# Feed-forward as two phases of Strassen block products beside an attention layer, on eight cores

**Trace summary.** The page is one execution under the profiler, slowest core; times in us unless marked ns, Lnnn a source line. Parts: engine busy times, 40 slices in busy tenths (PEclk is TensorE's granted clock), DMA queues, the critical chain, the costliest instruction groups (busy, mean ns, idle before and its releaser), DMA issues.

```text
span 3237.8 us, 40010 instructions; the slowest of 8 cores (3217.8 to 3237.8 us)
## 1 busy us (share of the span) xinstructions
PE 3073.0 (95%) x13623; PEld 1438.9 (44%) x13824; DVE 1308.2 (40%) x1900; ACT 784.0 (24%) x1696; POOL 126.0 (4%) x193
## 2 busy tenths in 40 slices
PE   4689999999999999998899999999999999999997
PEld 2334444444444444443444444444444444444443
DVE  3444444444444433331334333443343334333433
ACT  3322222222222211111222222222222222222222
POOL 2200000000000000010000000000000000000000
PEclk8799999999999999999999999999999999999999
DMA  5213333333333100143232134213322332143101
GB/s 189 85 69 102 95 100 101 105 104 98 104 104 100 58 27 27 40 116 93 79 104 78 47 124 143 69 36 118 117 86 71 104 105 88 69 130 105 62 17 52
DMA packets 103827, 284.97 MB, mean 88 GB/s; under 512 B 9056, under 2 KB 41824, under 8 KB 94416
## 3 DMA queue, kind: packets, MB, share of 16 engines
q1 hardware_dynamic: 82320, 184.59, 18.6%
q0 software_dynamic: 21312, 97.80, 9.3%
HBM read 225.53 MB, written 56.62 MB: 87 GB/s over the span
## 4 chain that ended last, share of the span: by engine, by line
PE 83%; DVE 6%; ACT 5%; issue 4%; DMA 2%; DVEq 0%; ACTq 0%; POOL 0%; another core or an unknown queue 0%; SPq 0%; POOLq 0%
PE pb L309 7%; PE pb L313 7%; PE pb L311 7%; PE pb L332 6%; PE pb L398 6%; PE pb L333 6%; PE pb L397 6%; PE pb L331 6%; PE pb L396 6%; PE pb L426 3%; PE pb L427 3%; DVE k_e L627 3%; PE pb L425 3%; PE pb L383 3%; PE pb L384 3%
## 5 line engine op out<-in xcount | busy, mean ns | idle before, releaser
L549 DVE SCALAR_TENSOR_TENSOR f_acc<-pb,f_acc 128x512 f32<-128x512 f32 x512 | 343.7, 689 | 199.0 <-PE pb L333 198.6
L332 PE MATMUL pb<-f_w2l,f_h1h 128*128 128x512 bf16 x1024 | 389.8, 381 | 3.6 <-issue 0.4
L309 PE MATMUL pb<-f_xnh,f_w1h 128*128 128x512 bf16 x1024 | 389.7, 381 | 3.5 <-DVE f_xnl L509 3.5
L311 PE MATMUL pb<-f_xnl,f_w1h 128*128 128x512 bf16 x1024 | 389.6, 380 | 0.0
L313 PE MATMUL pb<-f_xnh,f_w1l 128*128 128x512 bf16 x1024 | 389.4, 380 | 0.0
L333 PE MATMUL pb<-f_w2h,f_h1l 128*128 128x512 bf16 x1023 | 389.3, 381 | 0.0
L627 DVE RECIPROCAL k_e<-k_e 128x512 f32<-128x512 f32 x64 | 214.6, 3353 | 417.2 <-ACT k_e L725 417.2
L331 PE MATMUL pb<-f_w2h,f_h1h 128*128 128x512 bf16 x961 | 365.7, 381 | 17.2 <-DVE f_acc L549 17.1
L536 DVE SCALAR_TENSOR_TENSOR f_h1l<-f_h1f,f_h1h 128x512 bf16<-128x512 f32 x128 | 88.6, 692 | 564.4 <-ACT f_h1h L725 564.4
L725 ACT ACTIVATE f_h1f<-pb,r_b1f 128x512 f32<-128x512 f32 x128 | 87.9, 687 | 881.2 <-PE pb L313 874.9
L398 PE MATMUL pb<-w_wvh,a_xal 128*128 128x512 bf16 x511 | 193.7, 379 | 0.6
(11 more groups left out here) (142 smaller groups left out, 3819.5 us busy)
## 6 DMA issues: line engine op xcount, KB each, us to landing
f_w1f<-w_l SPq DMA_DIRECT2D x16, 1024.0 KB, 7.2
f_w2f<-w_l SPq DMA_DIRECT2D x16, 1024.0 KB, 5.1
w_wvh<-wv_hi SPq DMA_DIRECT2D x32, 512.0 KB, 7.9
w_wvl<-wv_lo SPq DMA_DIRECT2D x32, 512.0 KB, 9.5
w_wgh<-wg_hi SPq DMA_DIRECT2D x32, 512.0 KB, 10.1
w_wgl<-wg_lo SPq DMA_DIRECT2D x32, 512.0 KB, 11.8
w_woh<-wo_hi SPq DMA_DIRECT2D x32, 512.0 KB, 8.9
w_wol<-wo_lo SPq DMA_DIRECT2D x32, 512.0 KB, 11.3
```

Of the source, the lines that this page charges most:

```text
L309: te.matmul(bank[:], w1h[:, co:co + 128], xnh[:, tsl, k, :], start=(k == 0), stop=False)
L311: te.matmul(bank[:], w1h[:, co:co + 128], xnl[:, tsl, k, :], start=False, stop=False)
L332: te.matmul(rbank(n)[:], hh, w2l[:, wsl], start=False, stop=False)
L549: v.scalar_tensor_tensor(out=acc[j][:, dsl], in0=rbank(n)[:], scalar=1.0, in1=acc[j][:, dsl], op0=ALU.mult, op1=ALU.add).then_inc(s_rotfre ...
```

**Starting point.**

- time, median of 3 runs: 3253.63 us (3240.51, 3253.63, 3494.43)
- time of the profiled execution: 3239.33 us, span 3237.8 us on core 6
- TensorE (PE) busy: 3073.0 us, 95% of the span
- weight loads (PEld): 1438.9 us, 44%
- VectorE (DVE): 1308.2 us, 40%
- ScalarE (ACT): 784.0 us, 24%
- GpSimd (POOL): 126.0 us, 4%
- mean granted TensorE clock: 0.985 of full speed on core 6
- chain of waits, by engine: PE 83%, DVE 6%, ACT 5%, issue 4%, DMA 2%

**Reference program.**

```python
# x: (8, 2048, 1024); w1: (1024, 4096); w2: (4096, 1024); float32
xn = layernorm(x)                                   # eps 1e-5, no weights
def ffn(x, w1, b1, w2, b2):
    h = relu(einsum('bsd,dw->bsw', x, w1) + b1)     # 2048 x 4096 for each sequence
    return einsum('bsw,wd->bsd', h, w2) + b2
x = x + gated_linear_attention(xn, Wq, Wk, Wv, Wg, Wgk1, Wgk2, bgk2, Wo, g_norm_weight) \
      + ffn(xn, w1, b1, w2, b2)
```

**Patch.** Each layer's product is cut into 2x2 blocks and made by Strassen's method (in the form with shared sums) from 7 block products in place of 8. The first layer runs as phase A over 32 quads, a quad being 2 x 128 hidden columns and 2 x 512 tokens: 7 products of 12 matmuls each, 2688 matmuls of 128x512 where `f1` had 3072. The second layer runs as phase B over 64 units of 7 products of 6 matmuls: 2688 where `f2` had 3072. The shared sums of the products are kept in the same PSUM banks: ScalarE or VectorE copies a bank out between two products, and the next product goes on adding to it. The sums of blocks that are operands are made in float32 on VectorE and GpSimd, for x, for w1, for w2 and for the hidden values, and then each is split into high and low part, as each plain block is. All operands of x for one half of the tokens (4 pairs of token tiles) must be ready before that half's first product. The 14 operand pieces of a quad's hidden values (128 x 7168 bf16) are stored to DRAM from one of two buffers, and phase B loads them by units (128 x 3584 bf16) into one of four. The tiles of `acc` are loaded, and their bias added, at the turn from phase A to phase B.

```diff
@@ excerpt @@
+    quads = [(w, p) for w in range(NW) for p in range(2)]
+    NQ = len(quads)
+    A_POS = {1: 0, 2: 1, 6: 3, 5: 5, 7: 6, 4: 9, 3: 11}
+    a_order = sorted(((q, i) for q in range(NQ) for i in A_POS), key=lambda z: 7 * z[0] + A_POS[z[1]])
+    pa_no = {z: n + 1 for n, z in enumerate(a_order)}
...
+    bunits = [(g, p, jj) for g in range(NG2) for p in range(2) for jj in range(JC)]
+    B_POS = {1: 0, 2: 2, 6: 5, 5: 6, 7: 10, 4: 15, 3: 18}
+    b_order = sorted(((n, i) for n in range(NB) for i in B_POS), key=lambda z: 7 * z[0] + B_POS[z[1]])
+    pb_no = {z: n + 1 for n, z in enumerate(b_order)}
+    rows_of = lambda n: (8 * bunits[n][1] + bunits[n][2], 8 * bunits[n][1] + JC + bunits[n][2])
...
+    a_bank = lambda q, i: pb[4] if i == 2 else pb[2 + q % 2] if i in (5, 3) else pb[q % 2]
+    b_bank = lambda n, i: pb[6 + n % 2] if i == 2 else pb[3 + n % 3] if i in (5, 3) else pb[n % 3]
...
+        def a_product(q, i):
+            w, p = quads[q]
+            if i == 1 and q > 1:
+                te.wait_ge(s_r21, q - 1)
+            elif i == 2 and q > 0:
+                te.wait_ge(s_d11, q)
+            elif i == 6:
+                te.wait_ge(s_c1, q + 1)
+            elif i == 5 and q > 1:
+                te.wait_ge(s_d12, q - 1)
+            elif i == 7:
+                te.wait_ge(s_cu2, q + 1)
+            elif i == 4:
+                te.wait_ge(s_cu3, q + 1)
+            elif i == 3:
+                te.wait_ge(s_d22, q + 1)
+            if i == 1 and q < 2:
+                te.wait_ge(s_bl, 4 * JC * (p + 1))
+                te.wait_ge(s_Tl, 2 * JC * (p + 1))
+                te.wait_ge(s_Tlp, 2 * JC * (p + 1))
+            te.wait_ge(s_wl, 7 * w + W_AT[i])
+            bank = a_bank(q, i)
+            W, X = W1C[w % 2], XC[p]
+            for k in range(4):
+                te.matmul(bank[:], W[:, i - 1, 0, k, :], X[:, i - 1, 0, :, k, :],
+                          start=(i in (1, 2, 5) and k == 0), stop=False,
+                          skip_group_check=True)
+                te.matmul(bank[:], W[:, i - 1, 0, k, :], X[:, i - 1, 1, :, k, :],
+                          start=False, stop=False, skip_group_check=True)
+                last = te.matmul(bank[:], W[:, i - 1, 1, k, :], X[:, i - 1, 0, :, k, :],
+                                 start=False, stop=(k == 3), skip_group_check=True)
+            last.then_inc(s_pa, 1)
+
+        def b_product(n, i):
+            g, p, jj = bunits[n]
+
+            if i in (1, 5) and n > 2:
+                te.wait_ge(s_add, add_no[n - 3, 4 if i == 1 else 3])
+            elif i == 2 and n > 1:
+                te.wait_ge(s_add, add_no[n - 2, 2])
+            elif i in (6, 7, 4):
+                te.wait_ge(s_add, add_no[n, {6: 1, 7: 6, 4: 7}[i]])
+            elif i == 3:
+                te.wait_ge(s_add, add_no[n, 5])
+            if i == 1:
+                te.wait_ge(s_hld[n % 4], 16 * (n // 4 + 1))
+            if n % 8 == 0:
+                te.wait_ge(s_vl, 7 * (2 * g + 1) + W_AT[i])
+            bank = b_bank(n, i)
+            for z in range(2):
+                hh, hl = Hr[n % 4][:, z, 2 * (i - 1), :], Hr[n % 4][:, z, 2 * (i - 1) + 1, :]
+                W = W2C[(2 * g + z) % 4]
+                te.matmul(bank[:], hh, W[:, i - 1, 0, :], start=(i in (1, 2, 5) and z == 0), stop=False,
+                          skip_group_check=True)
+                te.matmul(bank[:], hh, W[:, i - 1, 1, :], start=False, stop=False, skip_group_check=True)
+                last = te.matmul(bank[:], hl, W[:, i - 1, 0, :], start=False, stop=(z == 1), skip_group_check=True)
+            last.then_inc(s_pb, 1)
...
+        for cp in range(JC):
+            turn(cp)
+        for n, (q, i) in enumerate(a_order):
+            a_product(q, i)
+            if n < JC:
+                turn(JC + n)
+
+        te.wait_ge(s_r21, NQ)
+        te.wait_ge(s_d12, NQ)
+        te.wait_ge(s_d11, NQ)
+        for n, i in b_order:
+            b_product(n, i)
+
 
...
+        def x_operands(cp):
+            p, jj = cp // JC, cp % JC
+            f11, f21, f12, f22 = lnf[cp % 2]
+            X = XC[p]
+
+            def lo(z, src, dst, hi):
+                v.wait_ge(s_bh, 4 * cp + z + 1)
+                v.tensor_tensor(out=dst, in0=src[:], in1=hi, op=ALU.subtract).then_inc(s_bl, 1)
+
+            lo(0, f11, flat(X[:, 0, 1, jj]), flat(X[:, 0, 0, jj]))
+            lo(1, f21, flat(X[:, 1, 1, jj]), flat(X[:, 1, 0, jj]))
+            if cp > 0:
+                v.wait_ge(s_hlst, 32 * cp)
+            lo(2, f12, hl12[:, 1, :], hl12[:, 0, :])
+
+            v.wait_ge(s_bl, 4 * cp + 1)
+            v.tensor_tensor(out=f11[:], in0=f12[:], in1=f11[:], op=ALU.subtract).then_inc(s_T, 1)
+            lo(3, f22, flat(X[:, 2, 1, jj]), flat(X[:, 2, 0, jj]))
+
+            v.wait_ge(s_T, 3 * cp + 1)
+            v.wait_ge(s_bl, 4 * cp + 3)
+            v.tensor_tensor(out=f12[:], in0=f22[:], in1=f12[:], op=ALU.subtract).then_inc(s_T, 1)
+            v.wait_ge(s_T, 3 * cp + 2)
+            v.wait_ge(s_bl, 4 * cp + 4)
+
+            v.tensor_tensor(out=f22[:], in0=f11[:], in1=f22[:], op=ALU.subtract).then_inc(s_T, 1)
+            for z, (i, src) in enumerate(((5, f11), (7, f12))):
+                v.wait_ge(s_Th, 4 * cp + z + 1)
+                v.tensor_tensor(out=flat(X[:, i - 1, 1, jj]), in0=src[:], in1=flat(X[:, i - 1, 0, jj]),
+                                op=ALU.subtract).then_inc(s_Tl, 1)
+
...
+        def h_early(q):
+
+            b = b11[q % 2]
+            v.wait_ge(s_pa, pa_no[q, 2])
+            v.wait_ge(s_c1, q + 1)
+            v.tensor_tensor(out=b[:], in0=a_bank(q, 2)[:], in1=b[:], op=ALU.add).then_inc(s_d11, 1)
+            if q > 1:
+                v.wait_ge(s_hst[q % 2], 16 * (q // 2))
+            v.wait_ge(s_h11, q + 1)
+            v.scalar_tensor_tensor(out=piece(q, 1, 1), in0=rows4(b[:]), scalar=0.0, in1=piece(q, 1, 0),
+                                   op0=ALU.max, op1=ALU.subtract).then_inc(s_l11, 1)
+
+        def h_late(q):
+            d11, d12, d22 = b11[q % 2], b12[q % 2], b22[q % 2]
+            v.wait_ge(s_h22, q + 1)
+            v.scalar_tensor_tensor(out=piece(q, 4, 1), in0=rows4(d22[:]), scalar=0.0, in1=piece(q, 4, 0),
+                                   op0=ALU.max, op1=ALU.subtract).then_inc(s_hlo, 1)
+            v.wait_ge(s_h21, q + 1)
+            v.tensor_tensor(out=piece(q, 2, 1), in0=rows4(b21[:]), in1=piece(q, 2, 0),
+                            op=ALU.subtract).then_inc(s_l21, 1)
+            v.wait_ge(s_pa, pa_no[q, 3])
+            v.wait_ge(s_cu2, q + 1)
+            v.tensor_tensor(out=d12[:], in0=a_bank(q, 3)[:], in1=d12[:], op=ALU.add).then_inc(s_d12, 1)
+            v.wait_ge(s_r12, q + 1)
+            if q > 0:
+                v.wait_ge(s_hS, 4 * q)
+            v.scalar_tensor_tensor(out=S1b[:], in0=d22[:], scalar=0.0, in1=d12[:],
+                                   op0=ALU.max, op1=ALU.add).then_inc(s_S1, 1)
+            v.scalar_tensor_tensor(out=S3b[:], in0=d11[:], scalar=0.0, in1=d12[:],
+                                   op0=ALU.max, op1=ALU.subtract).then_inc(s_S3, 1)
+            v.wait_ge(s_S1, q + 1)
+
+            v.scalar_tensor_tensor(out=S2b[:], in0=d11[:], scalar=0.0, in1=S1b[:],
+                                   op0=ALU.max, op1=ALU.subtract).then_inc(s_S2, 1)
+            for z, (i, src) in enumerate(((5, S1b), (7, S3b), (6, S2b), (3, b21))):
+                v.wait_ge(s_hS, 4 * q + z + 1)
+                v.tensor_tensor(out=piece(q, i, 1), in0=rows4(src[:]), in1=piece(q, i, 0),
+                                op=ALU.subtract).then_inc(s_hlo, 1)
+
+        def h_22(q):
+            v.wait_ge(s_pa, pa_no[q, 5])
+            v.wait_ge(s_cu3, q + 1)
+            b = b22[q % 2]
+            v.tensor_tensor(out=b[:], in0=a_bank(q, 5)[:], in1=b[:], op=ALU.add).then_inc(s_d22, 1)
+
...
+        stats(0)
+        stats(1)
+        x_operands(0)
+        w1_lo(0, W_ORDER)
+        for cp in range(1, JC):
+            stats(cp + 1)
+            x_operands(cp)
+        stats(JC + 1)
+        x_operands(JC)
+        stats(JC + 2)
+        h_early(0)
+        x_operands(JC + 1)
+        stats(JC + 3)
+        x_operands(JC + 2)
+        x_operands(JC + 3)
+        v.wait_ge(s_Tlp, 4 * JC)
+        for q in range(NQ):
+            w, p = quads[q]
+            h_22(q)
+            if q + 1 < NQ:
+                h_early(q + 1)
+            if w + 1 < NW:
+                w1_lo(w + 1, W_ORDER[5 * p:5 * p + 2 + 3 * (1 - p)])
+            h_late(q)
+            if q >= NQ - 2:
+                w2_lo(q - NQ + 2, W_ORDER)
...
+        def add(n, i):
+
+
+            j1, j2 = rows_of(n)
+            j, d = {1: (j1, 0), 2: (j1, 0), 6: (j1, 1), 3: (j1, 1), 7: (j2, 1), 5: (j2, 1), 4: (j2, 0)}[i]
+            if n < 8:
+                v.wait_ge(s_b2, row_no[j])
+            v.wait_ge(s_pb, pb_no[n, i])
+            if i in (2, 7, 3):
+                v.wait_ge(s_add, add_no[n, {2: 1, 7: 5, 3: 6}[i]])
+            dsl = slice(d * 512, d * 512 + 512)
```

(262 more changed lines are left out.)

735 lines of the change are left out of this document (372 added, 363 removed).

**After the run.** Run time went up by 3.2%.

The kernel became slower: 3353.24 us (median of 4 runs, 3340.98 to 3426.44) against 3249.15 us, ratio 1.0317, interval 1.0268 to 1.0366. The profiled execution spans 3339.4 us on its slowest core, core 5.

A forecast was written before the change was run, and what follows sets the result against it. TensorE was taken to bound the feed-forward. 167 us saved, less 25 for phase A, 20 for the start and 20 for the turn, gave 102 us off about 3245: 3143 us, range 3095 to 3200.

The forecast's parts named there:

- end near 1465 us: Kernel before: the feed-forward was taken to end near 1465 us, from a window holding the turn to attention.
- The saving: Both feed-forward layers: 768 of 6144 matmuls removed at 0.218 us each, 167 us less if TensorE stays fed.
- start, beyond that of before: Start of the feed-forward: operand sums precede the first product, TensorE dense only from about 145 us; 20 us more loss.
- phase A, its ring of stores: Phase A: first piece waits for the store two quads earlier; 19.1 us a quad, 25 us back over 32 quads.
- turn from A to B: Between the phases: ScalarE splits w2 in front of the last quad's copies, leaving TensorE idle some 20 us.
- phase B: Second layer: TensorE stays fed; a unit's matmuls take 9.2 us, VectorE's work some 6 us; no loss counted.
- The store: Phase A: a quad's 1.8 MB store was to land in 7.5 to 8 us.
- the work between the piece and the next store: Phase A: weight splits about 3 us, then the chain of relus, sums and splits some 8 us a quad.
- The rival's 22 us a quad: Phase A: stores land in 11 us, 95 us more, start 40 us later: about 3275 us; no chance of its own.

**Why the prediction was wrong.**

It forecast 3143 us, about 100 us faster, and the kernel took 3353 us, about 100 us slower.

The prediction also had the feed-forward of the kernel before end near 1465 us; its last matmuls start at 1452 us, which bears on no term of its sum.

**The saving was right.** 768 matmuls less at 0.216 us are 166 us, and TensorE does them no longer. The loss is in what was set against it. In the profiled executions, beside an ideal of 0.216 us a matmul:

| term | forecast | measured |
|---|---|---|
| matmuls saved | -167 | -166 |
| start, beyond that of before | +20 | +25 (150 us lost until TensorE runs steadily, against 125 us lost in the whole feed-forward before) |
| phase A, its ring of stores | +25 | +94 (676 us from 163 us on, less 568, less 13.5 of the turn) |
| turn from A to B | +20 | +40 (waits of 13.5, 14 and 12 us) |
| phase B | 0 | +110 (703 us, less 581, less 12 of the turn) |
| sum | -102 | +103 |

**Main cause, first half: phase B was taken as fed, and wasn't.** The prediction counted VectorE's work for a unit of phase B (7 adds of 0.69 us and the splits of w2, 6 us of 9.2) and concluded that TensorE would not wait. The step that failed is this one, from a busy share to no wait: a share says nothing of a queue that stands, and a term put at 0 was 110 us. The 32 jobs that split the attention's weights were never looked at, though the diff moves them into phase B, gives their low parts to GpSimd (2.2 us for 1024 columns where VectorE took 1.22), and puts five of them into each group of 8 units. Each is a ring over one buffer: load, ScalarE, GpSimd (4.3 us), then two stores and the next load, issued together. ScalarE begins jobs 17.9 us apart on average, so five take about 90 us, and 8 units of products take 73. ScalarE waits inside that ring ahead of its w2 splits, VectorE behind those, and the adds behind VectorE: TensorE waited 92.2 us in 14 long waits (one of them, 12.0 us, at the turn) for adds that are themselves 0.69 us. With the jobs' loads left out, and all their other work kept, the jobs began 14.6 us apart, those waits fell from 84.7 to 22.4 us and phase B from 690 to 611 us, all on one core and with the ring of phase A already open. With a second load buffer and all the work and traffic the kernel took 3198 us where it took 3251.

**Main cause, second half: the ring of phase A was seen and priced too low.** The prediction named it: a quad's first piece on ScalarE waits for the store of the quad two before, ahead of everything else in ScalarE's queue. It gave 18.5 to 20 us a quad and took 19.1. The trace shows 21.4 us in one turn of it, and 21.6 on average (676 us over 31.3 quads) against 18.1 us of matmuls. The store was estimated well (7.5 to 8 us forecast, 8 from issue to release). The term that was mis-sized is the work between the piece and the next store: 11 to 12 us forecast, 13.3 measured (410.45 to 423.79 us). In that turn two things stand that the forecast left out. VectorE too stands at the first piece (4.9 us), so its low parts queue up behind it, and ScalarE waits 2.1 us for VectorE's add of the last product. And VectorE's last four low parts took 5.7 us while GpSimd worked beside them; at 0.68 us, the least that one takes, they would be 2.7. The rival's 22 us a quad came near the measured pace, but by another way: it had the stores land in 11 us, and they landed in 6.6 (median). With nothing but this one piece moved behind the sums in both queues, phase A ended at 748 us in place of 839 and the kernel took 3251 us in place of 3353.

**The clock followed the feeding.** The mean granted clock in phase A was 0.91 and in phase B 0.93, where the feed-forward before ran at 1.00. For the most part it wasn't a cause of its own: with the store ring opened, it was 0.99 in phase A with the same arithmetic, and with the jobs' loads left out 0.99 in phase B. But it added to the price of the waits: in phase A TensorE was idle by its busy time for only 55 of the 108 us lost, and the rest is matmuls below full clock, behind pauses and, on this core, in one stretch of 140 us at 0.81.

**The two losses add up to the result.** The moved piece gave back 102 us and the second load buffer 53 us more (93 and 57 by the ratios to the kernel before, measured beside each); the kernel with both is 1.5% faster than the one before. The lost 65 us of start and turn were forecast in kind, at 40 us.

**What to carry to other kernels.**

When a change removes matmuls and adds operand work, price each stage by its rings and not by busy shares: follow every buffer from its last reader through the DMA to its next writer, and ask what stands behind that writer in the in-order queue of its engine. Look also at the passengers, here the weight jobs of a later stage: their waits stop everything that shares their engines. Put an instruction that waits for a DMA behind the work that others need, or give it one more buffer; and when a wait is taken away in an experiment, read the waits again, since another link of the same ring may have taken its place.

**What the runs showed of the hardware.**

VectorE was slowed by GpSimd at work on SBUF. Three splits of 128x512, with both inputs in SBUF, took 2.96 us in one quad and 4.03 in another; beside the slower ones GpSimd ran three operations end to end, beside the others one of 1.6 us. The shortest split of this kind took 0.68 us. At the turn, three took 8.31 us while GpSimd added the bias to tiles of `acc`. VectorE's rows, then GpSimd's:

```profile
418.01 4.03 DVE L636 TENSOR_TENSOR a_h<-a_S,a_h 128x512 bf16<-128x512 f32 x3
...
443.74 2.96 DVE L636 TENSOR_TENSOR a_h<-a_S,a_h 128x512 bf16<-128x512 f32 x3
...
860.85 8.31 DVE L649 TENSOR_TENSOR b_w2c<-b_w2f,b_w2c 128x512 bf16<-128x512 f32 x3
```

```profile
857.58 11.02 POOL L1280 TENSOR_TENSOR f_acc<-f_acc,b_b2bc 128x1024 f32<-128x1024 f32 x4
```

VectorE's 448 adds in phase B, which read PSUM and SBUF, took 0.67 to 0.69 us, whatever GpSimd did. The Trainium skill, SBUF — State Buffer, section "Who interferes with whom", states that a VectorE `tensor_tensor` with both inputs in SBUF contends with GpSimd's reads; the trace agrees.

From 240 to 380 us core 5 shows a granted clock of 0.81 without a pause:

```profile
240.00:380.00 140.00, 140.00 (x534) 57.97 (x533) 85.66 (x109) 55.55 (x93) 36.17 (x27) 0.81 0.31 109
```

That is neither of TensorE's two levels of 1.2 and 2.4 GHz; matmuls start 0.262 us apart there (289.70, 289.96). There 84 matmuls take 22.0 us, a little more than the ring, so TensorE had no pause and was the limit itself. Core 0 did 569 matmuls in the same stretch at a mean of 0.95, core 5 did 534, so the state cost core 5 some 9 us of the 105. Core 0, without it, ended phase A at 835 us and not at 839. The Trainium skill, TensorE: Matmul & The Clock Gate, section "Seeing it yourself", tells of a third state at 13/16 of 2.4 GHz, which is 0.81; the trace agrees with the figure. The page has the whole die in that state; here cores 4 and 5 showed 0.81 while 6 and 7, of the same die, had 0.95 and 0.96, and before the change all eight cores ran from 300 to 1400 us at 1.00. No run here shows what brings the state on.
